# An attention and expert kernel: the first split in halves with unread products on TensorE, and the second group's expert weights in 32 transfers

### What does this kernel compute?

```python
def _L0_attn_ref(x, Wq, bq, Wk, bk, Wv, bv, Wo, bo):
    q = (x @ Wq.T + bq).reshape(B, L, H, Dh)
    k = (x @ Wk.T + bk).reshape(B, L, H, Dh)
    v = (x @ Wv.T + bv).reshape(B, L, H, Dh)
    ...
    q = _rope(q, sin, cos)
    k = _rope(k, sin, cos)
    scores = jnp.einsum('bqhd,bkhd->bhqk', q, k) / jnp.sqrt(jnp.float32(Dh))
    attn = jax.nn.softmax(scores, axis=-1)
    out = jnp.einsum('bhqk,bkhd->bqhd', attn, v).reshape(B, L, D)
    return out @ Wo.T + bo
...
def _moe_group(x2, router_w, wg, wu, wd, top_k):
    scores = jax.nn.softmax(x2 @ router_w, axis=-1)
    expert_weights, expert_indices = lax.top_k(scores, top_k)
    ...
    gate = lax.ragged_dot(xs, wg, group_sizes)
    up = lax.ragged_dot(xs, wu, group_sizes)
    ys = lax.ragged_dot(jax.nn.silu(gate) * up, wd, group_sizes)
    ys = ys * flat_w[order][:, None]
    return jnp.zeros_like(x2).at[tok].add(ys)
...
x = _layernorm(x + _L0_attn_ref(x, ...))
x = _layernorm(x + _L0_ffn_ref(x, ...))   # the mean of the two groups
```

### What does the change do?

At the head: the first sequence's inputs come in quarters over two queues (SyncE's and ScalarE's), and a projection waits only for its own quarter. The swapped copies that the rotation needs are moved in halves, each once its half is projected, and VectorE rotates by halves (first_split), ahead of its small constants. The 24 transfers into the first stacks are shared out differently over the two queues, 12 on each. The second feature chunk's projections come 3 steps later, and VectorE's masks for it 1 step earlier. TensorE gets unread products, 128x128 by 128x512 into ps_o, which nothing reads: one in each of 19 steps from the first split on, and one in each step without a job from the first score block to the last before the attention's own step 0. In the expert stage: the second group's gate and up weights come in 32 transfers of 256 KB, one for each expert, paced 1 or 2 slots apart, where before there were 8 of 1 MB, 6 slots apart.

```diff
-FIRST_X, FIRST_Y = 16 * 3, 16 * 2
+UNREAD = 19
...
-        for c, at in enumerate((start - 56, start - 33 if b else start - 24)):
+        for c, at in enumerate((start - 56, start - 33 if b else start - 21)):
...
+        def first_split(vec):
+
+            steps = 0
+            for which in range(2):
+                f, swapped, part = feat[which], swapped_of(0, 0, which), parts[which]
+                for h in range(2):
+                    half = slice(h * HALF, (h + 1) * HALF)
+                    vec.wait_ge(s_bdrain, b_no["QK"[which], 0, 0, 2 * h + 1] + 1)
+                    vec.wait_ge(s_first_swap[which][h], 16 * 2)
+                    vec.tensor_tensor(f[:, half], f[:, half], trig[:, 0, half], ALU.mult).then_inc(s_turn, 1)
+                    vec.tensor_tensor(swapped[:, half], swapped[:, half], trig[:, 1, half], ALU.mult).then_inc(s_turn, 1)
+                    vec.wait_ge(s_turn, steps + 2)
+                    vec.tensor_tensor(f[:, half], f[:, half], swapped[:, half], ALU.add).then_inc(s_turn, 1)
+                    steps += 3
+                vec.wait_ge(s_turn, steps)
+                vec.tensor_scalar(part[:, 0, :].bitcast(I32), f[:, :].bitcast(I32), TOP12, None, ALU.bitwise_and).then_inc(s_mask, 1)
+                vec.wait_ge(s_mask, which + 1)
+                vec.tensor_tensor(part[:, 1, :], f[:, :], part[:, 0, :], ALU.subtract).then_inc(s_low, 1)
...
-        def first_part(eng, which, part):
+        def first_part(eng, which, part, mine):
 
             stk = (q_stack, k_stack)[which][0]
             eng.wait_ge(s_ones, 2 * NSTK)
-            eng.wait_ge(s_mask, which + 1)
-            for side in range(2):
-                for jj in range(PAIRS_U):
-                    head = 2 * jj + side
-                    for term, of, n in (Q_RUNS, K_RUNS)[which]:
-                        for i in range(n):
-                            if of + i == part:
-                                lo = side * SIDE + (term + i) * DH
-                                eng.dma_start(stk[lo:lo + DH, jj, :], parts[which][head:P:2 * G, part, :]).then_inc(s_stack[0], 16)
+            eng.wait_ge(s_low if part else s_mask, which + 1)
+            places = [(side, jj, term + i) for side in range(2) for jj in range(PAIRS_U)
+                      for term, of, n in (Q_RUNS, K_RUNS)[which] for i in range(n) if of + i == part]
+            for side, jj, term in places[mine]:
+                head = 2 * jj + side
+                lo = side * SIDE + term * DH
+                eng.dma_start(stk[lo:lo + DH, jj, :], parts[which][head:P:2 * G, part, :]).then_inc(s_stack[0], 16)
+
+        def first_x(eng, q):
+            eng.dma_start(x_t[:, :, q * QUARTER:(q + 1) * QUARTER],
+                          dram["x_t"][0, :, :, q * QUARTER:(q + 1) * QUARTER]).then_inc(s_quarter[q], 16)
 
         def attention_sync(sp):
-            sp.dma_start(w_q[:], dram["w_q"][:]).then_inc(s_xt, 16)
-            sp.dma_start(bias[:], dram["bias"][:]).then_inc(s_xt, 16)
-            sp.dma_start(x_t[:, :, :], dram["x_t"][0]).then_inc(s_xt, 16)
-            sp.dma_start(w_k[:], dram["w_k"][:]).then_inc(s_xt, 16)
+            sp.dma_start(bias[:], dram["bias"][:]).then_inc(s_wq, 16)
+            sp.dma_start(w_q[:], dram["w_q"][:]).then_inc(s_wq, 16)
+            first_x(sp, 1)
+            first_x(sp, 3)
             for dst, src in ((trig[:], "trig"), (consts[:], "consts"), (w_v[:], "w_v"), (w_o[:], "w_o"), (bo_row[:], "bo_row"),
                              (router[:], "router"), (tri, "tri")):
                 sp.dma_start(dst, dram[src][:]).then_inc(s_par, 16)
...
+            def first_swap():
+                for which in range(2):
+                    for h in range(2):
+                        half = slice(h * HALF, (h + 1) * HALF)
+                        sp.wait_ge(s_bdrain, b_no["QK"[which], 0, 0, 2 * h + 1] + 1)
+                        for lo, hi in ((0, P // 2), (P // 2, 0)):
+                            sp.dma_start(swapped_of(0, 0, which)[lo:lo + P // 2, half],
+                                         feat[which][hi:hi + P // 2, half]).then_inc(s_first_swap[which][h], 16)
...
             def first_stack():
-                first_part(sp, 1, 0)
-                sp.wait_ge(s_pool, SPLIT_STEPS)
-                first_part(sp, 1, 1)
+                first_part(sp, 0, 0, slice(6, 8))
+                first_part(sp, 0, 1, slice(0, 4))
+                first_part(sp, 1, 0, slice(0, 4))
+                first_part(sp, 1, 1, slice(0, 2))
...
             def first_stack():
-                first_part(act, 0, 0)
-                act.wait_ge(s_pool, SPLIT_STEPS - 1)
-                first_part(act, 0, 1)
+                first_part(act, 0, 0, slice(0, 6))
+                first_part(act, 1, 0, slice(4, 8))
+                first_part(act, 1, 1, slice(2, 4))
...
+            first_x(act, 0)
+            first_x(act, 2)
+            act.dma_start(w_k[:], dram["w_k"][:]).then_inc(s_wk, 16)
...
-                pe.wait_ge(s_xt, FIRST_X + 16 * (b + 1))
+                if b:
+                    pe.wait_ge(s_xt, 16 * b)
+                elif c == 0 and which == 0:
+                    pe.wait_ge(s_wq, 16 * 2)
+                    pe.wait_ge(s_quarter[q], 16)
+                elif c == 0 and q == 0:
+                    pe.wait_ge(s_wk, 16)
...
+            def unread():
+                pe.matmul(ps_o[:, :], w_q[:, 0, 0:P], x_t[:, 0, 0:HALF], start=True, stop=True)
...
+                if k_step(0, 0) <= t < k_step(0, 0) + UNREAD or (-LEAD <= t < 0 and t not in b_jobs):
+                    unread()
...
-                        chores += [(k_step(b, c) + 8 + c, 0, split_upper(b, c, 0)), (k_step(b, c) + 11 + c, 0, split_upper(b, c, 1))]
+                        at = k_step(b, c) + (8 + c if b else 10)
+                        chores += [(at, 0, split_upper(b, c, 0)), (at + 3, 0, split_upper(b, c, 1))]
...
+            first_split(vec)
...
+        def load_expert_gate_up(sp, e):
+
+            w = DC * 2 * HID
+            sp.dma_start(w_gu[1][:, e * w:(e + 1) * w], dram["w_gu1"][:, e].rearrange("p c s h -> p (c s h)")).then_inc(s_w1[e // WE], 16)
...
-                    load_gate_up(sp, 1, c)
+                    for j in range(WE):
+                        yield W1_AT + 6 * i + 3 * j // 2
+                        load_expert_gate_up(sp, WE * c + j)
...
-                    pe.wait_ge(s_w1[i // WE], 16)
+                    pe.wait_ge(s_w1[i // WE], 16 * WE)
```

More of the change, by code:

```diff
@@ L338, in program @@
         s_par, s_xt, s_y = sem("parameters_in"), sem("x_t_in"), sem("y_in")
+        s_wq, s_wk, s_quarter = sem("w_q_and_bias_in"), sem("w_k_in"), [sem(f"first_x_t_in{q}") for q in range(QUARTERS)]
+        s_turn, s_low = sem("first_rotation_step"), sem("first_lower_made")
+        s_first_swap = [[sem(f"first_swapped_in_{n}{h}") for h in range(2)] for n in "qk"]
         s_set, s_ones = sem("constants_made"), sem("ones_made")
@@ L382, in program, with wait_split @@
             pool_no[(name, args)] = count
-            count += {"split": SPLIT_STEPS, "bias_y": 1, "norm_o": 2 * DC, "choose": 0, "rank_sums": 0, "list": 0}[name]
+            count += {"split": SPLIT_STEPS if args != (0, 0) else 0, "bias_y": 1, "norm_o": 2 * DC, "choose": 0, "rank_sums": 0, "list": 0}[name]
         norm_o_done = lambda b: pool_no[("norm_o", (b,))] + 2 * DC
         split_done = lambda n: pool_no[("split", divmod(n, DC))] + SPLIT_STEPS
+        def wait_split(eng, n):
+            if n == 0:
+                eng.wait_ge(s_low, 2)
+            else:
+                eng.wait_ge(s_pool, split_done(n))
         listed_before = lambda b, t: 16 * (LISTS * (b * KC // 2 + (t // 2 if b < nb - 2 else 0)) + (TOPK * (t // 2) if b == nb - 2 else 0))
@@ L390, in wait_swapped @@
             n = b * DC + c
-            if (n, which) == (0, 1):
-                eng.wait_ge(s_y, FIRST_Y)
+            if n == 0:
+                eng.wait_ge(s_first_swap[which][1], 16 * 2)
             else:
-                eng.wait_ge(s_swap, 16 * 2 * (2 * n + which + (n == 0)))
+                eng.wait_ge(s_swap, 16 * 2 * (2 * n + which - 1))
         def rotate(eng, b, c, which):
@@ L529, in swap @@
                 sp.wait_ge(s_bdrain, b_no[("QK"[which], b, c, QUARTERS - 1)] + 1)
-                if which == 1 and (b, c) != (0, 0):
+                if which == 1:
                     sp.wait_ge(s_pool, pool_no[("split", (b, c))] + 3)
-                elif (b, c) != (0, 0):
-                    sp.wait_ge(s_pool, split_done(b * DC + c - 1))
-                arrived = s_y if (b, c, which) == (0, 0, 1) else s_swap
+                else:
+                    wait_split(sp, b * DC + c - 1)
                 for lo, hi in ((0, P // 2), (P // 2, 0)):
-                    sp.dma_start(swapped_of(b, c, which)[lo:lo + P // 2, :], feat[which][hi:hi + P // 2, :]).then_inc(arrived, 16)
-            def parts_out(b, c, which):
-                sp.wait_ge(s_pool, pool_no[("split", (b, c))] + 7 + which)
```

(33 more changed lines are left out.)

### Where does the old version spend its time?

One profiled execution on the slowest core, in us unless ns is written; L12 is line 12 of the kernel. 1 busy time (PEld: TensorE's weight loads), 2 busy tenths in 40 slices (PEclk: granted clock), 3 DMA queues, 4 the chain that ended last, 5 costly groups with the idle time before them and its releaser, 6 DMA issues.

```text
span 2327.3 us, 46664 instructions
## 1 busy us (share of the span) xinstructions
PE 2181.5 (94%) x13841; PEld 1123.8 (48%) x13841; DVE 1802.4 (77%) x3460; ACT 1575.6 (68%) x3453; POOL 1036.2 (45%) x886
## 2 busy tenths in 40 slices
PE   5999999999999999999999999999798899999984
PEld 3443333443443344344344434433277688788663
DVE  4788888898888889888988998897257855436666
ACT  1188887886878688687878868777734333467664
POOL 3211432215354443635444363535456777555443
PEclk6599999999999999999999999999899999999997
DMA  6323444434465454355444435565466577789996
GB/s 179 89 54 83 116 104 96 97 98 98 114 170 124 115 151 127 94 148 151 109 130 133 136 86 165 152 181 179 153 181 198 156 255 249 231 247 288 296 296 221
DMA packets 201138, 363.70 MB, mean 156 GB/s; under 512 B 31488, under 2 KB 140800, under 8 KB 196672
## 3 DMA queue, kind: packets, MB, share of 16 engines
q1 hardware_dynamic: 172568, 283.46, 44.5%
q0 software_dynamic: 27552, 75.67, 9.1%
q10 hardware_dynamic: 776, 1.59, 0.3%
HBM read 196.78 MB, written 136.03 MB: 143 GB/s over the span
## 4 chain that ended last, share of the span: by engine, by line
PE 75%; DVE 12%; DMA 5%; issue 3%; ACT 2%; SPq 1%; POOL 1%; ACTq 0%; DVEq 0%; POOLq 0%
PE ps_a L931 24%; PE ps_o L950 20%; DVE maxima_sb L1179 7%; PE ps_b L852 6%; PE ps_a L1713 6%; PE ps_b L862 3%; PE ps_b L921 3%; PE ps_b L1713 3%; PE ps_b L1735 3%; PE ps_a L1700 2%; DMA back_sb<-y_dram 2%; PE ps_o L1735 2%; ACT probs_sb L795 1%; PE ps_b L1722 1%; DMA x_rows_sb<-rows_dram 1%
## 5 line engine op out<-in xcount | busy, mean ns | idle before, releaser
L1179 DVE TENSOR_REDUCE maxima_sb<-ps_a 128x1 f32<-128x1024 f32 x1024 | 1233.9, 1220 | 196.0 <-PE ps_a L931 191.8
L795 ACT ACTIVATE probs_sb<-ps_b 128x512 f32<-128x512 f32 x2013 | 1086.9, 600 | 275.4 <-PE ps_b L921 242.5
L931 PE MATMUL ps_a<-k_stack_sb,q_stack_sb 48*128 48x512 f32 x2048 | 745.8, 455 | 44.8 <-DVE maxima_sb L1179 24.1
L921 PE MATMUL ps_b<-q_stack_sb,k_stack_sb 50*128 50x512 f32 x2013 | 743.5, 449 | 3.1 <-ACT probs_sb L795 1.7
L931 PEld LDWEIGHTS ps_a<-k_stack_sb,q_stack_sb 48*128 48x128 f32 x2048 | 310.6, 191 | 571.2 <-DVE maxima_sb L1179 275.5
L950 PE MATMUL ps_o<-probs_sb,v_sb_sb 128*32 128x512 f32 (+1 forms) x5400 | 582.7, 503 | 0.8 <-ACT probs_sb L795 0.5
L1564 POOL DMA_INDIRECT y_dram<-y_rows_sb,spot_sb x318 | 311.7, 980 | 227.6 <-ACT y_rows_sb L1634 133.3
L173 POOL DMA_INDIRECT rows_dram<-stage_sb,listed_sb x208 | 202.1, 972 | 296.7 <-PE ps_o L950 269.9
L921 PEld LDWEIGHTS ps_b<-q_stack_sb,k_stack_sb 50*128 50x128 f32 x2013 | 305.1, 185 | 45.3 <-ACT probs_sb L795 41.6
L1713 PE MATMUL ps_a<-w_gu_sb,x_cols_sb 128*128 x848 | 221.6, 384 | 0.4 <-issue 0.4
L950 PEld LDWEIGHTS ps_o<-probs_sb,v_sb_sb 128*32 128x32 f32 x5400 | 106.4, 108 | 234.4 <-issue 106.8
(11 more groups left out here) (244 smaller groups left out, 2357.0 us busy)
## 6 DMA issues: line engine op xcount, KB each, us to landing
x_rows_sb<-rows_dram SPq DMA_DIRECT2D x318, 129.5 KB
back_sb<-y_dram SPq DMA_DIRECT2D x80, 256.0 KB
parts_dram<-parts_q_sb SPq DMA_DIRECT2D x16, 1024.0 KB, 4.0
parts_dram<-parts_k_sb SPq DMA_DIRECT2D x16, 1024.0 KB, 4.7
w_gu_sb<-w_gu SPq DMA_DIRECT2D x16, 1024.0 KB, 6.4
swapped_sb<-feat_qk_sb SPq DMA_DIRECT2D x62, 256.0 KB, 3.8
q_stack_sb<-parts_dram SPq DMA_DIRECT2D x62, 256.0 KB, 5.1
k_stack_sb<-parts_dram SPq DMA_DIRECT2D x62, 256.0 KB, 6.6
```

The source lines that it names most:

```text
L795: act.activation(probs[t % NPR][:, j, :], src[:, :], ACT.Exp, scale=float(DH) ** -0.5).then_inc(s_bdrain, 1)
L921: pe.matmul(out[:, :], k_stack[u % NSTK][lo:lo + XROWS, jj, kc * P:(kc + 1) * P].bitcast(F32R), q_stack[u % NSTK][lo:lo + XROWS, jj, qh * ...
L931: ins = pe.matmul(out[:, kh, :], q_stack[u % NSTK][lo:lo + ROWS, jj, qt * P:(qt + 1) * P].bitcast(F32R), k_stack[u % NSTK][lo:lo + ROWS, j ...
L1179: vec.tensor_reduce(maxima[u % 2][:, 1 - k, i:i + 1], src[:, :, :].rearrange("p a q -> p (a q)"), AX.X, ALU.max).then_inc(s_adrain, 1)
```

### How fast was the old version?

| | |
|---|---|
| time, median of 3 runs | 2331.94 us (2326.05 to 2336.51) |
| the profiled execution's own time | 2329.06 us |
| its span | 2327.3 us |
| mean granted TensorE clock | 0.965 |
| TensorE busy | 2181.5 us (94%) |
| VectorE busy | 1802.4 us (77%) |
| ScalarE busy | 1575.6 us (68%) |
| GpSimd busy | 1036.2 us (45%) |
| chain that ended last, by engine | PE 75%, DVE 12%, DMA 5%, issue 3% |

### What was expected?

VectorE's row maxima were taken as the floor of the stage from 40 to 120 us, with about 19 us lost waiting for a slow TensorE. -7 - 15 - 1 = -23 us gave some 2309 us; predicted 2310, range 2299 to 2325.

### Faster or slower?

Change in run time: -0.65%.

The changed kernel took 2310.78 us (median of 20 executions, 2304.65 to 2330.53) against 2330.22 us for the kernel before beside it: ratio 0.9935, 95% interval 0.9917 to 0.9953. The profiled execution took 2306.9 us, its span is 2305.1 us.

What follows compares the result with a forecast made beforehand.

Steps and rivals of the forecast that it cites:

- Earlier scores, -7 us: At the head: rotation by halves and transfers spread over two queues start the scores at about 32 us, not 38.9: -7 us.
- The clock, -15 us: From 40 to 120 us: with TensorE at full clock, most of VectorE's 19 us of waiting goes: -15 us.
- The products, hence a clock "still at 2.4 GHz when the scores begin", hence the gain: At the head: unread products fill TensorE's idle stretch, so its clock should be full when the scores begin; behind the -15 us.
- The way to the other side, 2340 us: At the head: products don't hold the clock, lengthen seven steps by 1 us each and delay scores; about 2340 us; slower 0.04.
- Carried to the end: In the attention after the head: VectorE is near full there, so the head's gain should carry to the end.
- The weights, -1 us: In the expert stage: 256 KB weight transfers let token rows pass sooner, but TensorE is nearly full there: -1 us.

### Why was the prediction right, and where it was not?

The prediction added three terms, -7 us for earlier first scores, -15 us for a TensorE clock that stays full and -1 us for smaller weight transfers, to some 2309 us, and said 2310, range 2299 to 2325. The kernel took 2310.78 us against 2330.22, ratio 0.9935 (0.9917 to 0.9953).

The main cause of the gain is the granted clock of TensorE between the first scores and about 118 us. Before, it was 0.50 for 95.6 of the first 120 us, and VectorE's row maxima, the floor of that stretch, were held back: VectorE was busy 61.3 of the 80 us from 40 to 120. In the profiled execution of the changed kernel the clock is 1.00 throughout and VectorE is busy 73.9 of the same 80 us. The executions of the one changed kernel say the same: fifteen of the first twenty, with mean clocks of 0.982 to 0.987, took 2304.7 to 2312.8 us, and the five with 0.967 to 0.969 took 2328.7 to 2330.5, level with the kernel before.

That the unread products bring this clock is shown only for the kernel before, where they gained 12.4 us by themselves. In the rebuilt head the clock often comes back without them: on the mean, the 32 executions with them took 2316.0 us and the ten without 2316.2 (15.2 and 10.2 us less than the kernel before beside each of their two sets, and 12.8 us less without).

- **Earlier scores, -7 us: right.** They begin at 32.3 us in place of 38.9. The keys' mask is done 2.5 us earlier, since the swap and rotation by halves start under the projections. Most of the other 4 us comes from the transfers behind it: one queue used to issue the keys' twelve in a row (7.74 us), now two queues issue six each.
- **The clock, -15 us: right in mechanism and nearly in size, where it holds.** The lead over the kernel before grew from 6.6 us at the first scores to 23.2 us by the second of the attention's 32 units, so 16.6 us for the clock. With the unread products alone, put on the kernel before and the scores no earlier (40.0 us), the kernel took 2316.8 us beside 2329.2, which shows that the clock is worth time by itself.
- **The products, hence a clock "still at 2.4 GHz when the scores begin", hence the gain: right in two of three executions.** Of 32 executions of the changed kernel 21 took 2304.7 to 2315.2 us and 11 took 2324.3 to 2334.7. Their mean clocks were 0.981 to 0.987 and 0.967 to 0.971. In the first set the difference of about 0.017 over 2,328 us, at two to one, is an estimated 79 us more at half clock. The unread products are 19 ahead of the first score and seven in those of the following steps that have no other work. A trace with these seven taken out shows such a stretch, and that in its execution a full clock at the first score was not enough: the clock fell at about 35 us, where TensorE's work thins from 3.64 to 1.99 us in 4, and stayed down for 78.6 us; that execution took 2325.3 us. That the upper group of the changed kernel itself loses its clock at the same place is inferred from its mean clocks, not seen in a trace.
- **The way to the other side, 2340 us: right as a risk, half right as a mechanism, too high.** It had the 19 products run at 1.2 GHz and delay the scores, and seven more lengthen their steps by 1 us each. The delay was never seen: in none of the five traces with the products ahead of the scores did the clock fall while they ran. The lengthening fits: one such product took 2.08 us at the half clock and 1.12 at the full one, and among the kernels with the rebuilt head a second, upper group of times comes only in those with the seven. By an estimate from these two figures the seven cost 7 us when the clock is down, about what the earlier scores had given, which would explain why the upper group (2329.6 us in the first set) is level with the kernel before. The result itself was in no set slower.
- **Carried to the end: nearly.** The attention kept 18.7 of the 23.2 us. Of the 4.5 us that went, 4.2 went at two short clock losses between 540 and 560 us and between 940 and 960 us that the trace before does not have.
- **The weights, -1 us: not refuted, perhaps too small.** Alone on the kernel before they gave 2.0 us (ratio 0.9987, 0.9970 to 1.0004, which holds 0 and 1 us as well). From ScalarE's last copy of the maxima rows to the end, the seven profiled executions with 256 KB transfers took 690.7 us on average against 694.4 in the three with 1 MB, 3.7 us less.
- **Not foreseen: the terms don't add.** Without any unread product the changed kernel took 2316.7 us beside 2329.2, a gain of 12.5 us where the first term alone would give 7 and the weights 2. Its clock came back at about 42 us, fell again at 62 and was back before 90: 47.6 us of half clock, not 95.6. The whole change gave 19.4 us in its first set and 9.8 in its second. Beside the rebuilt head without them, the products make the best executions better (2304.7 to 2315.2 us, against 2310.4 to 2321.7) and leave a third of them at the level of the kernel before. Why the clock comes back early without products is not shown.

That the first set's median came within 1 us of 2310 is partly luck. The median is that of a mixture: another twelve executions of the same kernel gave 2319.8 us (ratio 0.9957, so inside the range, but within the 0.5% to which the prediction gave 0.14). And in the profiled execution three misses offset each other: 1.6 us more from the clock, 4.5 us lost in the attention, and 2.5 us more than forecast in the expert stage.

In these traces TensorE's clock fell after idle or thin stretches: before, TensorE was idle from 19.2 us on and the clock was 0.60 from 22 to 26 us and 0.50 after. The profile shows 1.00 ahead of the first product too, but there the first four projection products of the changed kernel took 2.07 us together, as much as four of the same shape at 0.50 later on, so the clock was in fact the half one. The Trainium skill ("TensorE: Matmul & The Clock Gate", section "What's actually happening") says that the clock is halved by default and that activity releases it. The idle half of that agrees with these rows. The busy half does not cover this case: TensorE was busy 20.00 of 20 us from 40 to 60 us before, at 0.50 throughout. The same section of the Trainium skill says that the point at which the clock rises at a kernel's start varies from run to run. No run here isolates that point; what the runs show is that the mean clock differs between executions of the one changed kernel, from 0.967 to 0.987.

### What carries over to other kernels?

Where an engine's idle time ahead of a busy stage costs TensorE's clock, look at how long the clock stays down in the stage behind it, not only at the gap: here a wait of 20 us cost 16.6 us more in the 80 us behind it. Filler products over the gap alone may not be enough if the next stage begins with thin steps (one trace), and fillers inside those steps cost about 1 us each when the clock is down all the same. Try the change without the fillers as well: here the rebuilt head alone did as well on the mean. And judge such a change by many executions with the granted clock of each: two sets of the same kernel had medians of 2310.8 and 2319.8 us.

### What did the runs show of the hardware that was not expected?

- A clock that has fallen may not come back for a long time under dense work: 78.6 us at 0.50 with TensorE busy 20.00 of 20 us from 40 to 60 us, in the kernel with the first 19 products only; 95.6 us before.
- It may come back after less work than that: without any products it rose at about 42 us, after 5.76 us of work in the 10 us from 30 to 40. With the second chunk's projections 3 steps earlier it stayed at 0.50 through 80 us, after 6.99 us of work in the same 10.
- The same program takes one of two ways from execution to execution, 2309 or 2329 us, with nothing between in 20 executions.
- The granted clock that the profile shows ahead of and in TensorE's first few us of work (1.00) is not what its products ran at: four took 2.07 us there, as at 0.50.
